# Attention products in pieces between the projections, and biases added by VectorE, in a fused decoder layer

### Which function is being tuned?

```python
def _L0_xattn_ref(q, k, v, Wq, bq, Wk, bk, Wv, bv, Wo, bo):
    H, HD = 16, 16
    bs, sl, nf = q.shape
    Q = (q @ Wq.T + bq).reshape(bs, sl, H, HD)
    K = (k @ Wk.T + bk).reshape(bs, sl, H, HD)
    V = (v @ Wv.T + bv).reshape(bs, sl, H, HD)
    score = jnp.einsum('bshd,bsgd->bshg', Q, K)     # heads against heads, for each token
    weight = jax.nn.softmax(score, axis=-1)
    attn = jnp.einsum('bshg,bsgd->bshd', weight, V).reshape(bs, sl, nf)
    return attn @ Wo.T + bo

x = x + _L0_attn_ref(_layernorm(x), ...)
x = x + _L0_xattn_ref(_layernorm(x), ctx_2048, ctx_2048, ...)
x = x + _L0_ffn_ref(_layernorm(x), ...)
```

### What was edited?

The 32x32 products are split by two helpers and stand in pieces between the projections: the weighted values (6, 5 and 5 of the 16 column groups) from before the bias of the output projection to after the self-attention's output projection, the scores (4, 6 and 6) around the two halves of the key and value projection. So TensorE waits for `qf_ok` and `ao_ok` ahead of the output projection and no longer behind it. The key, value and query biases are no longer products: VectorE adds them as it takes the projections out of PSUM, keys and values in one instruction at the head of its step, queries behind the subtraction of the maxima; ScalarE's three copies go. ScalarE's Exp of the scores moves behind the copies of hT and xT. The bias of the output projection stays a product. The token pipeline was a loop before and is one after.

```diff
         k_p = prod[:, 1, :].rearrange("p (b h i) -> p b h i", b=2, h=H)
         v_p = prod[:, 2, :].rearrange("p (b h i) -> p b h i", b=2, h=H)
+        kv_p = prod[:, 1:3, :].rearrange("p n (b h i) -> p n b h i", b=2, h=H)
         q_t = prod[:, 3, 0:512].rearrange("p (c h t) -> p c h t", h=H, t=2)
         k_t = prod[:, 3, 512:1024].rearrange("p (c h t) -> p c h t", h=H, t=2)
...
                     step(Step(eng, turn, q, 4))
+        def heads(flat):
+            return flat.rearrange("p (h d) -> p h d", h=H)
         def gate(eng, tick):
...
                 last.then_inc(s[done], 1)
-            def bias(bank, b):
-                mm(bank, ident[:], b, start=True, stop=False)
             def project(bank, lhs, w, done, biased=False):
                 for k in range(KC):
                     last = mm(bank, lhs[:, k, :], w[:, k], start=(k == 0 and not biased), stop=(k == KC - 1))
                 last.then_inc(s[done], 1)
+            def weighted(st, first, last):
+                if st.on(T2):
+                    for c in range(first, last):
+                        for j in range(4):
+                            r = slice(PADW * j, PADW * (j + 1))
+                            done = mm(QQ[r, c * PADW:(c + 1) * PADW], v_s[r, st.par(T2), c, :], pr_t[r, c, :],
+                                      start=True, stop=True)
+                    if last == NP:
+                        done.then_inc(s["av_ps"], 1)
+            def scores(st, first, last):
+                if st.on(T1):
+                    for c in range(first, last):
+                        for j in range(4):
+                            r = slice(PADW * j, PADW * (j + 1))
+                            done = mm(KK[r, c * PADW:(c + 1) * PADW], q_t[r, c].rearrange("p h t -> p (h t)"),
+                                      k_t[r, c].rearrange("p h t -> p (h t)"), start=True, stop=True)
+                    if last == NP:
+                        done.then_inc(s["sc_ps"], 1)
             def step(st):
...
                     st.wait("act_ok", C2)
                     flip(TB, x1n, "x1T_ps")
+                if st.on(T2):
+                    st.wait("prt_ok", T2)
+                    st.wait("vs_ok", T2)
+                    st.wait("qf_ok", A1)
+                    st.wait("ao_ok", T2 + 1)
+                    gate(pe, s["tick"])
+                    weighted(st, 0, 6)
                 if st.on(C1):
                     st.wait("s_ok", A2)
-                    bias(S[:, 2, 0:D], b_x[:, 3, :])
+                    mm(S[:, 2, 0:D], ident[:], b_x[:, 3, :], start=True, stop=False)
                     st.wait("attT_ok", C1)
                     project(S[:, 2, 0:D], attT, W_o, "Wo_ps", biased=True)
+                weighted(st, 6, 11)
                 if st.on(A2):
                     st.wait("oT_ok", A2)
                     project(S[:, 3, 0:D], oT, w_o, "wo_ps")
+                weighted(st, 11, NP)
                 if st.on(C2):
                     st.wait("act_ok", C2)
...
                     mm(TB[:, D:D + E], before[:], mask_h[:], start=True, stop=False)
                     mm(TB[:, D:D + E], ones_h[:], seen[:, st.par(C2), :], start=False, stop=True).then_inc(s["pos_ps"], 1)
-                if st.on(T2):
-                    st.wait("prt_ok", T2)
-                    st.wait("vs_ok", T2)
-                    st.wait("qf_ok", A1)
-                    st.wait("ao_ok", T2 + 1)
-                    gate(pe, s["tick"])
-                    for c in range(NP):
-                        for j in range(4):
-                            r = slice(PADW * j, PADW * (j + 1))
-                            last = mm(QQ[r, c * PADW:(c + 1) * PADW], v_s[r, st.par(T2), c, :], pr_t[r, c, :],
-                                      start=True, stop=True)
-                    last.then_inc(s["av_ps"], 1)
                 if st.on(A1):
                     st.wait("qf_ok", A1)
...
                     st.wait("scm_ok", T1 + 1)
                     gate(pe, s["tick"])
-                    for c in range(NP):
-                        for j in range(4):
-                            r = slice(PADW * j, PADW * (j + 1))
-                            last = mm(KK[r, c * PADW:(c + 1) * PADW], q_t[r, c].rearrange("p h t -> p (h t)"),
-                                      k_t[r, c].rearrange("p h t -> p (h t)"), start=True, stop=True)
-                    last.then_inc(s["sc_ps"], 1)
+                    scores(st, 0, 4)
                 if st.on(A2):
                     st.wait("kv_cp", B)
                     st.wait("v_ok", A1)
-                    bias(TA[:], b_x[:, 1:3, :].rearrange("p n d -> p (n d)"))
                     pe.wait_ge(c_in[st.par(A2)], st.dma(A2))
-                    project(TA[:], c_t[:, st.par(A2)], lent[:, 2048:3072].rearrange("p (k d) -> p k d", k=KC), "kv_ps", biased=True)
+                    mm(TA[:], c_t[:, st.par(A2), 0, :], W_kv[:, 0].rearrange("p n d -> p (n d)"), start=True, stop=False)
+                scores(st, 4, 10)
+                if st.on(A2):
+                    mm(TA[:], c_t[:, st.par(A2), 1, :], W_kv[:, 1].rearrange("p n d -> p (n d)"), start=False, stop=True
+                       ).then_inc(s["kv_ps"], 1)
+                scores(st, 10, NP)
                 if st.on(C1):
                     st.wait("h_ok", C1)
...
                     st.wait("attT_ok", C1)
                     st.wait("s_ok", A1)
-                    bias(S[:, 1, 0:D], b_x[:, 0, :])
                     st.wait("x1T_ok", B)
-                    project(S[:, 1, 0:D], x1T, W_q, "Q_ps", biased=True)
+                    project(S[:, 1, 0:D], x1T, W_q, "Q_ps")
                 if st.on(A0):
                     st.wait("xn_ok", A0)
...
                 return bank.rearrange("p (k t) -> p k t", t=P)
-            def kv_heads(bank):
-                return bank.rearrange("p (h d) -> p h d", h=H)
             def step(st):
                 if st.fixed and st.n < 4:
                     for f in range(4 * st.n, 4 * st.n + 4):
                         act.dma_start(fill[f], zeros).then_inc(z_in, 16)
-                if st.on(B):
-                    st.wait("kv_ps", B)
-                    st.wait("kt_ok", B + 2)
-                    nc.scalar.copy(k_p[:, st.par(B), :, 0:DK], kv_heads(TA[:, 0:D]))
-                    st.wait("vt_ok", B + 2)
-                    copy(v_p[:, st.par(B), :, 0:DK], kv_heads(TA[:, D:2 * D]), "kv_cp")
                 if st.on(B):
                     st.wait("mv_b_ok", B)
...
                     rsqrt((r_a[:, 0:1], r_a[:, 1:2]), mv_a[:, 1:2], eps[:, 0:1], 1.0, st, "ln_a_ok", "r_a_ok", A0)
                     normal(xn, x_t[:, st.par(A0), :], mv_a, r_a, st, "a", A0)
-                if st.on(B):
-                    st.wait("Q_ps", B)
-                    st.wait("qt_ok", B + 2)
-                    copy(q_p[:, st.par(B), :, 0:DK], kv_heads(S[:, 1, 0:D]), "Q_cp")
-                if st.on(T1):
-                    st.wait("scm_ok", T1)
-                    st.wait("prt_ok", T1 + 1)
-                    A_(pr, scm, ACT.Exp).then_inc(s["pr_ok"], 1)
                 if st.on(C1):
                     st.wait("hT_ps", C1)
...
                     st.wait("xT_ps", A0)
                     copy(xT[:], tiles(QQ[:, 0:D]), "xT_ok")
+                if st.on(T1):
+                    st.wait("scm_ok", T1)
+                    st.wait("prt_ok", T1 + 1)
+                    A_(pr, scm, ACT.Exp).then_inc(s["pr_ok"], 1)
                 if st.on(A1):
                     st.wait("o_ps", A1)
...
             def step(st):
+                if st.on(B):
+                    st.wait("kv_ps", B)
+                    st.wait("kt_ok", B + 2)
+                    st.wait("vt_ok", B + 2)
+                    tt(kv_p[:, :, st.par(B), :, 0:DK], TA[:].rearrange("p (n h d) -> p n h d", n=2, h=H),
+                       b_x[:, 1:3, :].rearrange("p n (h d) -> p n h d", h=H), ALU.add).then_inc(s["kv_cp"], 1)
                 if st.on(T2):
...
                     tt(scm, kk, mx[:].rearrange("p (c o) -> p c o", o=1).to_broadcast([P, NP, PADW]), ALU.subtract
                        ).then_inc(s["scm_ok"], 1)
+                if st.on(B):
+                    st.wait("Q_ps", B)
+                    st.wait("qt_ok", B + 2)
+                    tt(q_p[:, st.par(B), :, 0:DK], heads(S[:, 1, 0:D]), heads(b_x[:, 0, :]), ALU.add).then_inc(s["Q_cp"], 1)
                 if st.on(C1):
...
```

### Where does the old version spend its time?

The page is one execution under the profiler, slowest core; times in us unless marked ns, Lnnn a source line. Parts: engine busy times, 40 slices in busy tenths (PEclk is TensorE's granted clock), DMA queues, the critical chain, the costliest instruction groups (busy, mean ns, idle before and its releaser), DMA issues.

```text
span 1138.3 us, 39924 instructions
## 1 busy us (share of the span) xinstructions
PE 931.7 (82%) x14427; PEld 758.4 (67%) x14427; DVE 653.1 (57%) x2006; ACT 519.6 (46%) x1894; POOL 436.0 (38%) x485
## 2 busy tenths in 40 slices
PE   2767898899999999999999986653999999999300
PEld 2546767776878778787878765542888888888200
DVE  1213655765787768777777756651444444444598
ACT  1324445634656456465656533211555555555100
POOL 4000014233535344353535353562555555565200
PEclk9778988988999999999999988765999999999755
DMA  6996035411111121111111121311454445454597
GB/s 224 425 425 280 17 104 145 141 35 33 46 32 51 32 51 30 35 46 37 46 37 46 38 75 58 113 39 56 147 161 158 155 159 159 152 163 158 190 326 267
DMA packets 83010, 139.29 MB, mean 122 GB/s; under 512 B 14561, under 2 KB 67425, under 8 KB 80865
## 3 DMA queue, kind: packets, MB, share of 16 engines
q1 hardware_dynamic: 62688, 66.64, 19.9%
q0 software_dynamic: 17920, 37.84, 9.7%
q10 hardware_dynamic: 2304, 33.56, 7.0%
HBM read 62.29 MB, written 75.69 MB: 121 GB/s over the span
## 4 chain that ended last, share of the span: by engine, by line
PE 67%; DVE 12%; issue 8%; ACT 6%; DMA 3%; POOL 2%; DVEq 1%; ACTq 1%; SPq 0%; POOLq 0%
PE S L718 7%; PE KK L703 6%; PE QQ L703 6%; PE S L522 6%; PE TA L522 6%; PE QQ L535 5%; PE KK L535 5%; PE TB L652 3%; PE TB L513 3%; PE KK L611 3%; DVE w L1211 3%; PE TA L518 3%; PE S L597 2%; PE QQ L580 2%; PE S L518 2%
## 5 line engine op out<-in xcount | busy, mean ns | idle before, releaser
L1312 POOL DMA_INDIRECT results<-v_s,dcol x160 | 153.4, 959 | 134.9 <-issue 89.1
L1269 POOL DMA_INDIRECT expert_rows<-hrow,slot x128 | 123.8, 967 | 185.6 <-DVE slot L1089 143.9
L1276 POOL DMA_INDIRECT token_lists<-tid,slot x128 | 122.7, 959 | 39.0 <-issue 38.7
L1284 POOL TENSOR_TENSOR resid<-resid,y 128x256 f32 (+1 forms) x32 | 23.1, 721 | 268.2 <-DVE y L1021 258.7
L718 PE MATMUL S<-w,v_t 128*128 x320 | 102.1, 401 | 0.1
L1103 DVE MAX8 top<-TB 128x8 f32<-128x32 f32 x32 | 6.4, 200 | 141.5 <-ACT eg L841 141.5
L703 PE MATMUL QQ<-w,kblk 128*128 x320 | 83.2, 383 | 0.0
L703 PE MATMUL KK<-w,kblk 128*128 x320 | 83.2, 383 | 0.0
L818 ACT ACTIVATE r_a<-mv_a 128x1 f32<-128x1 f32 x32 | 6.5, 203 | 161.3 <-DVE mv_a L1080 158.7
L1173 DVE COPY v_s<-S 128x256 f32<-128x256 f32 x160 | 67.9, 425 | 21.2 <-PE S L718 8.7
L535 PEld LDWEIGHTS QQ<-xT,w 128*128 128x128 f32 x512 | 68.7, 209 | 2.8 <-ACT xT L738 0.9
(11 more groups left out here) (227 smaller groups left out, 2308.4 us busy)
## 6 DMA issues: line engine op xcount, KB each, us to landing
expert_rows<-resid ACTq DMA_DIRECT2D x16, 2048.0 KB, 26.7
soft<-expert_rows SPq DMA_DIRECT2D x160, 128.0 KB
w<-results SPq DMA_DIRECT2D x32, 512.0 KB, 4.7
w<-in_w SPq DMA_DIRECT2D x5, 2048.0 KB
x_t<-in_x SPq DMA_DIRECT2D x32, 128.0 KB
c_t<-in_ctxT SPq DMA_DIRECT2D x32, 128.0 KB
out<-soft SPq DMA_DIRECT2D x32, 128.0 KB, 3.5
results<-v_s,dcol POOLq DMA_INDIRECT x160
```

The lines of the kernel that those rows point to most:

```text
L1269: gp.indirect_dma_start(out=expert_rows_d, out_offset=bass.IndirectOffsetOnAxis(ap=slot[:, st.par(C3), k:k + 1], axis=0), in_=hrow[:, st.p ...
L1276: gp.indirect_dma_start(out=list_d, out_offset=bass.IndirectOffsetOnAxis(ap=slot[:, st.par(C3), k:k + 1], axis=0), in_=tid[:, st.par(C3), ...
L1312: gp.indirect_dma_start(out=results_d, out_offset=bass.IndirectOffsetOnAxis(ap=dcol[:, st.par(SCATTER, 8):st.par(SCATTER, 8) + 1], axis=0) ...
```

### How fast was the old version?

| | before |
|---|---|
| median of 3 runs | 1144.04 us (1140.22 to 1152.22) |
| profiled execution, its own time | 1139.97 us |
| its span | 1138.3 us |
| mean granted TensorE clock | 0.896 of full |
| PE busy over the span | 931.7 us (82%) |
| DVE busy over the span | 653.1 us (57%) |
| ACT busy over the span | 519.6 us (46%) |
| from 569 to 655 us: PE, DVE, ACT busy | 83.79, 66.36, 49.58 of 86 us; clock 1.00 |

### What did the forecast say?

It took the VectorE chain, lengthened by the later output projection, to bound each step despite TensorE's spared work: 0.6 to 0.9 us more a step, about 0.65 x 32 = 21 us, giving 1165 us, between 1137 and 1186.

### Faster or slower?

Change in run time: +3.4%.

| | before | after |
|---|---|---|
| median of 4 runs | 1144.28 us (1140.22 to 1152.22) | 1186.01 us (1183.61 to 1187.47) |
| ratio to before, 95% interval | | 1.0345 (1.0301 to 1.0389), slower |
| profiled execution, its own time | 1139.97 us | 1183.61 us |
| span | 1138.3 us | 1182.0 us |

The change costs 42 us. First the lines of the page that answer to the table of before: busy time of each engine, and the queues.

A forecast was written before the change was run, and what follows sets the result against it.

The forecast's parts named there:

- TensorE is spared 1.4 us of biases and 0.3 of waiting for hT a step: TensorE's step: biases 0.97 and 0.45 us, hT's earlier copy 0.3; about 1.7 us, 50 over 32 tiles if nothing else bound.
- The key and value addition lasts 0.69 us: Head of VectorE's step: the addition takes 0.69 us, so qf and the statistics leading to x1n come that much later.
- the query addition costs nothing: VectorE: adding the query bias falls into its idle time and costs nothing.
- The output projection, and VectorE's addition to resid, comes later by 1.3 us: TensorE needs qf before the output projection: 0.69 us, first weighted-values piece and hand-over delay the resid addition about 1.3 us.
- the VectorE chain does not shrink, and TensorE idles at the flip of xn: From resid to mv_a VectorE is packed, 7.5 us, then xn; TensorE's own work falls some 2 us, so it idles.
- hT's earlier copy and the wait that already ends some steps: Set against the 1.3 us: hT's 0.3 us and the existing wait, leaving 0.6 to 0.9 us more a step.
- The sum, 32 steps times 0.65 us: Whole pipeline: growth a step, less where a lowered clock makes TensorE longer, about 0.65 x 32 = 21 us.
- slower by over 1%: Whole kernel's time: slower by over 1%, chance 0.66; within 1% 0.2, faster by over 1% 0.14.

### Why was the prediction right in its direction and half of the size?

The forecast was 1165 us (1137 to 1186), 21 us more; measured were 1186.0 us, 42 us more. Slower was right, and the time lies at the very edge of the range. Most of the 42 us have a cause that the forecast did not have at all; the part that it did reason about came, by an estimate given below, to about 6 us.

**The main cause: TensorE fetches its loop again on every turn.** Moving the changed loop on in the instruction stream, by 20 one-column products ahead of the pipeline and nothing else, brings the time from 1186.0 to 1153.0 us: 33 of the 42 us. The instruction queue falls from 41 packets of 16 KB between 250 and 450 us to 1, and the wait of some 3.2 us at the head of each of the loop's 11 turns (11 x 3.2 = 35) disappears. The other way round, the kernel before, with its loop untouched but moved by 200 instructions, goes from 1145.7 to 1229.9 us, with 37 packets in that stretch; 12.5 of these 84 us are the 50 products that moved it. With the attention products in pieces but the biases left on TensorE, so that the loop lay where it did before, only 1 packet came. So the cause is where the loop lies; the change moved it there by taking bias products away ahead of it.

The Trainium skill, "Runtime: NRT & Kernel Launch", section "Instruction fetch mechanics", says that fetching is sequential, in blocks of 16 KiB (256 instructions), and that a taken branch whose target is not in the current window of two pages forces a fetch before execution goes on. The trace agrees with the size of a packet (0.67 MB in 41) and with the stall at the loop's head (2.69 us in one turn, and 0.66 us more one product into the next bank, KK). It does not bear the window out: a turn leaves 1663 TensorE instructions in the trace before and 1647 after, more than six blocks, and yet the loop before ran with 3 packets in 200 us; here the measurement decides. The same section gives TensorE room for 2048 instructions; both loops are shorter by their records, and yet the changed one, and the old one when moved by 200, were fetched again. A loop that fits by its count is thus no proof against it. The exact condition stays open: the old loop moved by 120 instructions was not fetched again. It was slower all the same, by 1 to 3%, with 3.9 us of that from the products that moved it and the rest unexplained.

**What is left of the change, +9 us,** splits in two by the runs with one part alone. With the biases on VectorE and ScalarE's new order, but no pieces, the kernel took 1137.3 us against 1143.9 before; the pieces on top of that, 1153.0, cost 15.7; the pieces alone on the old kernel, 1158.8, cost 14.9. With the fetching: -6.6 + 15.7 + 33.0 = 42.1 us. Two of these kernels carry the 20 added products, which put off TensorE's first flip of xn by 3.5 us. By estimate, then, the biases gain 10 us and the whole change, without fetching and without padding, costs about 9.1 - 3.5 = 5.6 us, 0.5%.

Where the time goes inside a step is shown by one way through both engines: from TensorE's flip (transpose) of xn to VectorE's qf, on to VectorE's addition to resid, on to its statistics mv_a, and over ScalarE's xn back to the flip. The means of 20 steps in the loop, in us:

| kernel | flip to qf | qf to resid | resid to mv_a | mv_a to flip | step |
|---|---|---|---|---|---|
| before | 7.94 | 1.79 | 7.45 | 2.27 | 19.44 |
| biases on VectorE alone | 8.20 | 1.63 | 7.44 | 2.30 | 19.56 |
| scores alone in pieces | 8.05 | 1.80 | 7.42 | 2.65 | 19.92 |
| all pieces, biases on TensorE | 7.86 | 2.93 | 8.00 | 1.87 | 20.66 |
| changed, its loop moved on | 8.21 | 2.98 | 8.00 | 1.85 | 21.04 |

The last part is 1.85 us when TensorE is ready for xn (12 of the 20 steps before); what is above it is TensorE being late. And the whole profiled executions, cut at flips of xn, in us:

| kernel | to the first flip | to the 12th | 20 steps, to the 32nd | to the end |
|---|---|---|---|---|
| before | 26.8 | 237.8 | 388.8 | 484.9 |
| changed | 26.0 | 224.7 | 453.9 | 477.4 |
| changed, its loop moved on | 29.5 | 222.5 | 420.8 | 477.6 |

The fetching stands in the 20 steps: 453.9 against 420.8 us is 33.1. (The pipeline works on its first tiles from 27 us on, and not only from the 95 us named at the start.) Step by step of the forecast:

- *TensorE is spared 1.4 us of biases and 0.3 of waiting for hT a step, 50 us in all, but this does not reach the end.* Right, though 1.7 us over 32 tiles are 54 us; the sum for the time does not use it. With only the biases moved, TensorE waits 1.13 us for xn and 0.63 for x1n in a clear step, and the kernel gained 0.5%, by estimate 0.9% without the added products.
- *The key and value addition lasts 0.69 us and moves x1n and qf by as much; the query addition costs nothing.* The length is right, 0.68 us, and the queries' 0.41 us fall into a wait that is still 2.55 us long. The delay is not: qf comes 0.27 us later after the flip, not 0.69 (8.21 against 7.94).
- *The output projection, and VectorE's addition to resid, comes later by 1.3 us.* Near in size, and made up otherwise: from the flip to that addition it is 1.46 us more, of which 1.19 us are the wait for qf and the first piece ahead of the projection (1.14 us with the pieces alone) and only 0.27 VectorE's own addition, for which the forecast had 0.69.
- *From there the VectorE chain does not shrink, and TensorE idles at the flip of xn.* Right, it idles 1.14 us there in a step of 20.86. But the chain also grew, by 0.64 us, and the forecast had nothing for that: the self-attention's output projection, now behind a second piece, is awaited for 0.54 us.
- *Of the 1.3 us, hT's earlier copy and the wait that already ends some steps take off so much that the step grows by 0.6 to 0.9 us.* Wrong: this term, the growth of a step, was mis-sized. In a clear step, one without such lateness, this chain already set the pace before, so there was hardly anything to take off, and the 0.64 us were missing: a clear step grew from 18.9 us (7.94 + 1.79 + 7.36 + 1.85) to 21.0. Part of it is that cutting the runs up costs TensorE time. The scores and the halves of the projection around them grew from 2.92 to 3.61 us when only they were split, and the w_o products behind a piece from 0.86 to 1.06 us.
- *The sum, 32 steps times 0.65 us.* Wrong in that it takes one growth for all steps, with a small discount for a lowered clock. In the 20 steps of the loop the changed kernel in a good place needs 32 us more (420.8 against 388.8, 1.6 us a step: the 2.1 of a clear step less 0.5 for those that were longer before, in which TensorE was late). Between the first flip and the 12th it needs 15.3 us less, and behind the loop 7.3 us less. In the early steps the granted clock was higher, 1.00 against 0.91 from 142 to 313 us. What the lower level, 1.2 GHz, costs shows in the key and value bias of the kernel before: at a granted clock of 0.50, from 418 to 420 us, it takes 1.86 us (418.22 to 420.08) instead of 0.97. How much of the 15.3 and 7.3 us is the clock and how much the biases' length or other hold-ups of the kernel before was not separated; splitting only the scores showed the same trade, 9.6 us more in the 20 steps, 7.7 less ahead of them, the clock from 142 to 313 us at 0.98, and no difference in time.

So both the total and the call of slower by over 1% owe to luck. The fetching that was not foreseen (+33 us) made up for early and late steps that took back most of the longer clear steps; without it, and without the padding, the change would by the estimate above have cost 0.5%.

### What carries over to other kernels?

When a hardware loop is long, look at the instruction queue of the page before reading anything into a difference: packets that arrive while the loop runs meant here that the loop was fetched again, and a few dummy instructions ahead of it tell placement from substance, once their own time is taken off. Time saved on the busiest engine is worth only what the next chain leaves: measure that chain from one hand-over to the next, as it did not shrink here with the engine's load. Small products cut into pieces and spread between large ones went with a higher granted clock but lengthened each step; a step's time must be weighed over all steps, not only over the clear ones.

### What did the runs show of the hardware?

- The place of an unchanged loop in TensorE's instruction stream changed the time of its 20 steps from 388.8 to 468.0 us, by a fifth, the largest effect of all runs here. The kernel's time rose by 7.65% (1229.88 us against 1145.72), with 12.5 us of that from the products that moved the loop.
- The old loop, when fetched again, stalled at its head and at points 512 and 768 recorded instructions apart, both multiples of 256.
- A float32 product of one column is not cheap: 50 of them, 100 matmuls, took 17.9 us (21.34 to 39.24 us), 0.18 us a matmul, where those of 128 columns next in line took 0.21 us in the kernel before (16 from 27.91 to 31.31 us).
- A product of 128x256 that follows 32x32 products takes longer: 1.06 us for the two of w_o (four matmuls) behind a piece, 0.86 us behind others like it. What makes it so was not tried.
- The granted clock fell less when 32x32 products stood in pieces. From 142 to 313 us it was 0.91 before and with only the biases moved, 0.97 with the pieces alone, 0.98 with the scores alone in pieces, and 1.00 in the changed kernel with its loop in a good place.
